# Two normalised tiles first in the prologue, most semaphore counts set by SP, and POOL's scaling kept away from two of DVE's operations

## The chip, the cores and the metric

One core of a Trainium2 chip runs the whole kernel. The metric is the device time of one execution in microseconds (us), the median of several runs. The engines are PE (TensorE, matmuls and transposes), DVE (VectorE), ACT (ScalarE), POOL (GpSimd) and SP (SyncE, which here issues DMAs and, after the change, sets semaphores). Each engine runs its own instructions in order and waits on semaphores for the others.

## The reference

The data are eight batches of 128 rows of 128 features, `x`, and eight of the same shape, `ctx_1024`, with one mask per batch. Four blocks follow each other, each added to `x`: a cross-attention with eight heads of 64 (keys from the context and from the rows, queries from the rows), a feed-forward net of three pairs of quantised layers with a low-rank addition, a second cross-attention with rotary embeddings, and a gated net with block-wise four-bit quantisation. The change touches the first attention and what prepares it, so this part is shown:

```python
x = layer_norm(x, ln_x_w, ln_x_b)                    # here x is ctx_1024: "context"
latents = layer_norm(latents, ln_l_w, ln_l_b)        # latents = layer norm of the rows
q = latents @ Wq
kv = jnp.concatenate([x, latents], axis=1) @ Wkv
k, v = jnp.split(kv, 2, axis=-1)
q, k, v = map(to_heads, (q, k, v))
q = l2norm(q) * q_scale
k = l2norm(k) * k_scale
sim = jnp.einsum('bhid,bhjd->bhij', q, k) * SCALE
attn = softmax(where(full_mask, sim, max_neg))
out = jnp.einsum('bhij,bhjd->bhid', attn, v)
return layer_norm(out.transpose(0, 2, 1, 3).reshape(b, m, INNER) @ Wo, ln_o_w, ln_o_b)
# of the net behind it, per layer: w = q.astype(float32) / 7.5 - 1.0, times a scale per 16 columns
```

## The kernel before

The order of all work is written out by hand, engine by engine. A tile t is one batch (0 to 7), and `par` is t modulo 2, the buffer it uses.

**Prologue.** DVE prepares mask rows and turned bias rows, PE transposes the 30 parameter rows, the turned bias rows and the mask into columns (`vcol`, `rbcol`, `maskcol`), then the eight weights of the second attention (`w1_s`, into `w1T`) and the six low-rank factors (`lb_rows`, into `lbT`), which ACT copies out. DVE takes means and variances of all eight context tiles and then of all eight tiles of rows (`bn_stats`, `bn_aggr`, `vpe`); POOL raises each set of eight to the power -1/2 (`rstd`). DVE then normalises (`cn` for the context, `xl` for the latents) tiles 0 and 1, dequantises the net's weights (`w_deq`, two operations of 128x768) and writes the mask rows.

**Projection loop** (`project`, `project_acts`, `project_vecs`). Per tile PE multiplies the transposed context by the keys' and values' halves of `wkv_s`, transposes the next tile's `cn` and `xl`, and multiplies the latents by `wq_s` and `wkv_s`: five products into five banks of PSUM. ACT squares three of them and copies the values; DVE copies three (`save_qk`, into `raw`) and sums the squares (`ssq`), and in between normalises tile t+2. POOL's `norms(t)` raises the 24 sums of a tile to the power -1/2 (`rn`), and `scale_qk(t)` multiplies queries and keys by them (`qkn`, 128x1536). POOL does `norms` 0 and 1, `scale_qk` 0 and 1, `norms` 2 to 6 in a row, `scale_qk(2)`, `norms(7)`, `scale_qk(3)`, and then adds a bias to all rows.

**Attention loop** (`attend0_mms`, `attend0`, `attend0_vecs`, `scale_qk`). Iteration t attends tile t and prepares tile t+1: PE transposes its scaled keys and queries, ACT copies them, DVE narrows them to bf16 (`narrow_q0`, twice `narrow_k0`), PE forms scores, DVE takes maxima (`maximum0`). In iterations 2 to 6 DVE also finishes the rows of tile t-2, the last step of which is `x_rows_normed`.

**Counts.** The waits count from two tiles before the first, so 57 semaphores must be raised at the start. PE does this ahead of its first transpose:

```python
for s, n in credits:
    pe.sem_inc(s, n)
pe.wait_ge(vchain, 1)
```

## Time and profile before

| | us |
|---|---|
| median of 3 runs | 323.97 (323.44 to 326.98) |
| the profiled execution, its own time | 324.49 |
| its span, first to last instruction | 322.5 |
| PE / DVE / ACT / POOL busy | 258.3 / 242.4 / 128.3 / 107.8 |
| mean granted TensorE clock | 0.919 |

The span is what the profile covers; 2.0 us of the execution's own time lie outside it. Busy times of engines overlap, so they don't add up. A view by time is needed to tell which engine's work ends last in each stage.

### The profile page before, as it was taken

The page shows a single profiled execution, that of the slowest core. Times are in us where ns is not written, and L with a number is a line of the kernel's source. Part 1 is how long each engine was busy: PE and PEld are TensorE (multiplying, and loading weights), DVE is VectorE, ACT ScalarE, POOL GpSimd, SP SyncE. Part 2 cuts the span into 40 slices and gives each one's busy share as a digit, 9 for nine tenths or more (in the row PEclk, how much of TensorE's full clock was granted, in tenths as well). Part 3 has the DMA queues.
Part 4 walks back from the last instruction along what each step waited for, and adds up shares of the span by engine and source line. Part 5 has one row for each costly group of instructions (what it writes and reads, how often), then busy time and mean ns, then how long its engine had stood idle before and what let it go on. Part 6 is the DMA issues. An engine that isn't in the chain of part 4 may idle for free.

```text
span 322.5 us, 5653 instructions
## 1 busy us (share of the span) xinstructions
PE 258.3 (80%) x1914; PEld 174.8 (54%) x1914; DVE 242.4 (75%) x613; ACT 128.3 (40%) x231; POOL 107.8 (33%) x84
## 2 busy tenths in 40 slices
PE   0469979987899999999779999765988863927945
PEld 0334434566788788888655555423655532515534
DVE  0677999755468778669979666897679878699792
ACT  0147868550514542453122244554456431411211
POOL 4214999994304315011242211252102221131110
PEclk9999999997899999999999999995799995885885
DMA  7900000000000000200000000000000000000001
GB/s 206 323 16 1 0 0 0 2 0 2 0 2 1 2 2 0 69 2 0 4 0 0 0 2 2 0 0 2 0 2 2 3 2 0 0 0 2 17 16 33
DMA packets 9682, 5.76 MB, mean 18 GB/s; under 512 B 2198, under 2 KB 9146, under 8 KB 9658
## 3 DMA queue, kind: packets, MB, share of 16 engines
q1 hardware_dynamic: 8576, 4.30, 5.1%
q10 hardware_dynamic: 1081, 1.14, 1.0%
q8 instruction: 15, 0.25, 0.3%
q14 instruction: 10, 0.07, 0.1%
HBM read 4.92 MB, written 0.52 MB: 17 GB/s over the span
## 4 chain that ended last, share of the span: by engine, by line
PE 58%; DVE 28%; issue 7%; ACT 3%; DMA 1%; POOL 1%; ACTq 1%; DVEq 0%
PE outs L1494 9%; DVE negmax L1134 4%; PE ring L1435 3%; PE scores L1477 3%; PE scores L1804 3%; PE scores L1393 3%; PE scores L1401 2%; PE outs L1414 2%; PE scores L1410 2%; PE scores L1395 2%; PE ring L1455 2%; PE scores L1610 2%; PE outs L1508 2%; DVE big L936 2%; DVE big L948 2%
## 5 line engine op out<-in xcount | busy, mean ns | idle before, releaser
L367 POOL TENSOR_TENSOR rn<-ssq,mhalf 128x24 f32 (+1 forms) x8 | 33.2, 4168 | 12.3 <-DVE ssq L841 12.2
L1494 PE MATMUL outs<-big,pe_room 128*128 128x96 f32 x256 | 35.5, 294 | 0.6 <-ACT pe_room L561 0.6
L1494 PEld LDWEIGHTS outs<-big,pe_room 128*128 128x128 f32 x256 | 32.8, 205 | 4.1 <-issue 2.1
L877 DVE TENSOR_REDUCE negmax<-ring 128x4 bf16<-128x1024 f32 x16 | 19.5, 1221 | 9.2 <-PE ring L1459 9.2
L371 POOL TENSOR_TENSOR qkn<-big,rn 128x1536 f32<-128x1536 f32 x8 | 22.1, 2762 | 9.3 <-PE ring L1435 9.1
L1134 DVE TENSOR_REDUCE negmax<-ring 128x4 bf16<-128x1024 f32 x16 | 19.5, 1220 | 3.7 <-PE ring L1688 3.6
L678 ACT ACTIVATE pe_room<-scores 128x1024 f32<-128x1024 f32 x16 | 15.5, 1021 | 16.1 <-PE scores L1711 16.1
L838 DVE COPY big<-scores 128x512 f32 (+1 forms) x24 | 16.4, 685 | 4.5 <-ACT pe_room L514 4.4
L428 POOL TENSOR_TENSOR rstd<-vpe,mhalf 128x4 f32<-128x4 f32 x8 | 8.1, 1010 | 28.7 <-DVE vpe L907 28.7
L1477 PEld LDWEIGHTS scores<-big 64*128 64x128 f32 x256 | 16.9, 189 | 0.4
L867 DVE CAST pe_room<-big 128x512 bf16<-128x512 f32 x16 | 10.0, 624 | 9.4 <-ACT big L549 7.4
L1477 PE MATMUL scores<-big 64*128 64x128 f32 x256 | 16.9, 272 | 0.0
L514 ACT ACTIVATE pe_room<-scores 128x512 f32<-128x512 f32 x24 | 14.4, 599 | 6.0 <-PE scores L1393 3.5
L555 ACT ACTIVATE big<-ring,kscol 128x512 f32<-128x512 f32 x8 | 5.5, 687 | 28.1 <-PE ring L1435 28.1
L841 DVE TENSOR_REDUCE ssq<-pe_room 128x512 f32 (+1 forms) x24 | 16.2, 676 | 0.0
L396 POOL TENSOR_TENSOR rstd<-vpe,mhalf 128x1 f32<-128x1 f32 (+1 forms) x8 | 4.4, 556 | 34.0 <-DVE vpe L961 34.0
L1435 PE MATMUL ring<-cst,qkn 128*128 128x128 f32 x96 | 14.4, 279 | 0.5 <-DVE mblk L885 0.3
L1804 PE MATMUL scores<-wguT,big 128*128 128x352 f32 x32 | 13.6, 582 | 0.7 <-ACT big L714 0.7
L448 POOL TENSOR_TENSOR rstd<-vpe,mhalf 128x1 f32<-128x1 f32 x8 | 4.5, 568 | 27.9 <-DVE vpe L1159 27.9
L1816 PE MATMUL ring<-cst,big 128*128 128x128 f32 (+1 forms) x24 | 4.8, 355 | 11.3 <-POOL big L343 8.8
L343 POOL TENSOR_TENSOR big<-big,sc 128x704 f32<-128x704 f32 (+2 forms) x5 | 7.4, 1470 | 18.1 <-DVE big L949 18.1
L902 DVE BATCH_NORM_STATS2 stat<-scores 128x6 f32<-128x128 f32 x32 | 7.1, 283 | 7.8 <-PE scores L1610 5.4
(264 smaller groups left out, 651.9 us busy)
## 6 DMA issues: line engine op xcount, KB each, us to landing
c_rows<-in_ctx SPq DMA_DIRECT2D x1, 512.0 KB, 4.8
x_rows<-in_x SPq DMA_DIRECT2D x1, 512.0 KB, 6.1
qkn<-in_w SPq DMA_DIRECT2D x1, 512.0 KB, 8.1
wkv_s<-in_wkv SPq DMA_DIRECT2D x1, 512.0 KB, 9.1
out_rows<-x_rows SPq DMA_DIRECT2D x8, 64.0 KB, 1.5
cst<-in_consts ACTq DMA_DIRECT2D x1, 454.0 KB, 7.4
bc<-in_vecs ACTq DMA_DIRECT2D x1, 384.0 KB, 7.0
qkn<-in_qweights SPq DMA_DIRECT2D x1, 384.0 KB, 7.3
```

The lines of the kernel that those rows point to most:

```text
L367: nc.gpsimd.tensor_tensor(rn[:, t, :], ssq[:, t, :], mhalf[:, :], ALU.pow).then_inc(normed, 1)
L371: nc.gpsimd.tensor_tensor(qkn[par][:, :, :].rearrange("p k (h d) -> p (k h) d", d=DH0), raw[:, t, :, :].rearrange("p k (h d) -> p (k h) d" ...
L514: nc.scalar.activation(sq[:, k * 512:(k + 1) * 512], banks[(2, 4, 5)[k]], ACT.Square)\
L678: nc.scalar.activation(probs1[t % 2][half], S[half][:, :], ACT.Exp).then_inc(C.expd, 1)
L838: nc.vector.tensor_copy(raw[:, t, k, :], banks[(2, 4, 5)[k]]).then_inc(copied, 1)
L841: nc.vector.tensor_reduce(ssq[:, t, k * H:(k + 1) * H], sq[:, k * 512:(k + 1) * 512].rearrange("p (h d) -> p h d", d=DH0), axis=AX.X, op=A ...
L877: nc.vector.tensor_reduce(negmax0[par][:, :].rearrange("p (e k) -> p e k", e=2)[:, :, 2 * g:2 * g + 2], ring[:, :].rearrange("p (e k n) -> ...
L1134: nc.vector.tensor_reduce(negmax1[par][:, :].rearrange("p (r c) -> p r c", r=4)[:, 2 * g:2 * g + 2, 0:2], ring[:, :].rearrange("p (r e n) ...
L1435: last = nc.tensor.transpose(R[which % 2][:, pair * P:(pair + 1) * P], qkn[par][:, (1, 0, 2)[which], pair * P:(pair + 1) * P], ident)
L1477: last = mm(S[half][:, e * 512 + pair * P:e * 512 + (pair + 1) * P], kT0[par][rows, pair, keys], qT0[par][rows, pair, :], start=False, sto ...
L1494: last = mm(O[h // 4][:, (h % 4) * VN:(h % 4 + 1) * VN], probs[half][:, e * PAIRS + pair, :], v0[:, t, half, h * V0:h * V0 + VN], start=(h ...
L1804: last = mm(banks[2 + 2 * (t % 2) + k][:, 0:FF], xqT[t // 4][:, (t % 4) * P:(t % 4 + 1) * P], wguT[:, k, :], start=True, stop=True)
```

## The change

1. **Prologue.** DVE takes the statistics of context tiles 0 and 1 and of row tiles 0 and 1 alone, POOL raises two values each time, and DVE normalises context tile 0, copies `vcol`, and normalises latents 0 and tile 1. The statistics of the other six tiles of each follow, with one power operation of 2x6 values; after them come the gate, the mask and the turned bias rows. PE transposes and projects the context of tile 0 before it transposes latents 0. The transposes of `w1_s` and `lb_rows`, `rb_rot` and `mask_f` go behind the projections of tiles 0 to 3, four at a time, through bank 7 (`preparations`, `prepared`). ACT now writes `maskrow`. The projection loops of PE and ACT are written out tile by tile.
2. **Loads.** On SP's queue `wkv_s` and `wq_s` come before `w1_s`, and the large constants and `bc` move from ACT's queue to SP's. `qw_i` has its own memory.
3. **Counts.** PE raises 9 semaphores; SP raises the other 48 after its loads are issued.
4. **Dequantising** moves from DVE to POOL, behind `scale_qk(1)`. The turned weights (`w1rot`) move to DVE's place ahead of tile 6.
5. **Attention.** `scale_qk(t)` for t of 3 and more also waits until DVE has narrowed tile t-2; `x_rows_normed` goes from between the two maxima to the end of the iteration.

```diff
-        def loop_sem(name, n=1):
+        late_credits = []
+        def loop_sem(name, n=1, late=True):
             s = sem(name)
-            credits.append((s, 2 * n))
+            (late_credits if late else credits).append((s, 2 * n))
             return s
...
             sp.dma_start(x_rows[:, :, :], x_src).then_inc(ld["x"], 16)
-            sp.dma_start(w1_s, w1.rearrange("m o i -> o m i")).then_inc(ld["w1"], 16)
-            sp.dma_start(lb_rows[:, :, :], lora_b.rearrange("l o r -> o l r")).then_inc(ld["lora"], 16)
             sp.dma_start(wkv_s[:, :], wkv).then_inc(ld["wkv"], 16)
             sp.dma_start(wq_s[:, :], wq).then_inc(ld["wq"], 16)
+            sp.dma_start(w1_s, w1.rearrange("m o i -> o m i")).then_inc(ld["w1"], 16)
+            sp.dma_start(cst[:, C_ROPE:NCONST], consts[:, C_ROPE:NCONST]).then_inc(ld["cst"], 16)
+            sp.dma_start(lb_rows[:, :, :], lora_b.rearrange("l o r -> o l r")).then_inc(ld["lora"], 16)
...
+            for s, n in late_credits:
+                sp.sem_inc(s, n)
             sp.wait_ge(w4_zero, 1)
...
             def scale_qk(t, par):
                 pool.wait_ge(A.xposed, count(t - 2, 2, 3))
+                if t >= 3:
+                    pool.wait_ge(A.lo_ready, count(t - 2, 2, 3))
...
             for t in range(2):
                 norms(t)
             pool.wait_ge(normed, count(1))
+            pool.wait_ge(prep_ps, 3)
             for t in range(2):
                 scale_qk(t, t)
+            pool.wait_ge(ld["ffn"], 32)
+            nc.gpsimd.tensor_scalar(w_deq, qw_i, 1.0 / 7.5, -1.0, ALU.mult, ALU.add).then_inc(w_deq_half, 1)
+            pool.wait_ge(w_deq_half, 1)
+            nc.gpsimd.tensor_tensor(w_deq.rearrange("p l (g c) -> p (l g) c", c=GROUP),
...
+            act.wait_ge(ld["mask"], 48)
+            mask_operand(0)
+            latent_operand(0, 0)
+            mask_operand(1)
+            for t in range(4):
+                project_acts(t, t % 2, True)
+                prepared(t)
...
+            first_stats(0, range(0, 2))
+            first_stats(1, range(0, 2))
+            dve.wait_ge(powed, 1)
+            normalize_context(0, 0).then_inc(c_ready, 2)
+            vector_columns()
             dve.wait_ge(powed, 2)
-            normalize(0, 0)
+            normalize_latents(0, 0)
             normalize(1, 1)
-            ffn_and_rotation_weights()
+            first_stats(0, range(2, B))
+            first_stats(1, range(2, B))
+            gate_column()
+            mask_and_bias_rows()
+            project_vecs(0, 0, True)
+            project_vecs(1, 1, True)
             attention_constants()
...
                 maximum0(t + 1, 1 - par, 0)
-                if behind >= 2:
-                    x_rows_normed(t - 2, par)
                 maximum0(t + 1, 1 - par, 1)
...
                 divide(A, t, 1, DH0)
+                if behind >= 2:
+                    x_rows_normed(t - 2, par)
...
             pe.wait_ge(prep_v, 1)
-            transposes(0, 0)
+            pe.wait_ge(c_ready, 2)
+            nc.tensor.transpose(R[0][:, 0:P], cn[:, 0, :], ident).then_inc(c_ready, 1)
             pe.wait_ge(ld["wkv"], 16)
+            project_context(0, 0)
+            pe.wait_ge(lnT_ready, count(0, 0, 2))
+            pe.wait_ge(ln_ready, count(0))
+            nc.tensor.transpose(R[0][:, P:2 * P], xl[:, 0, :], ident).then_inc(xposed, 1)
+            transposes(1, 1)
             pe.wait_ge(ld["wq"], 16)
-            pe.wait_ge(prep_a, 3)
-            with pe.Fori(0, B // 2 - 1) as i:
-                project(2 * i, 0)
-                project(2 * i + 1, 1)
+            project_queries(0, 0)
+            project_latents(0, 0)
+            preparations(0)
+            for t in range(1, 4):
+                project(t, t % 2)
+                preparations(t)
+            for t in range(4, B - 2):
+                project(t, t % 2)
```

PE at the start of the program, before the change. Names are outputs and inputs; in brackets are the semaphores waited for.

```order
L1363 MATMUL ring<-cst,vec_rows 128x30 [waits ld_vec,ld_ident,vchain]
L1364 MATMUL ring<-cst,rb_rot 128x4
L1365 MATMUL ring<-cst,mask_f 128x8
L1369 MATMUL scores<-cst,qkn 128x128 [waits ld_w1]
L1369 MATMUL scores<-cst,qkn 128x128 x7
L1373 MATMUL outs<-cst,lb_rows 32x128 [waits ld_lora]
L1373 MATMUL outs<-cst,lb_rows 32x128 x5
L1380 MATMUL ring<-cst,cn 128x128 [waits lnT_ready,ln_ready,prep_v]
L1381 MATMUL ring<-cst,xl 128x128
L1421 UNCONDITIONAL_BRANCH [waits prep_a,ld_wq,ld_wkv]
```

The same place with the change:

```order
L1418 MATMUL ring<-cst,vec_rows 128x30 [waits ld_vec,ld_ident]
L1479 MATMUL ring<-cst,cn 128x128 [waits c_ready,prep_v]
L1454 MATMUL scores<-wkv_s,cT 128x512 [waits copied,squared,lnT_ready,ld_wkv]
L1456 MATMUL scores<-wkv_s,cT 128x512 [waits v_saved]
L1484 MATMUL ring<-cst,xl 128x128 [waits ln_ready,lnT_ready]
L1441 MATMUL ring<-cst,cn 128x128 [waits lnT_ready,ln_ready]
L1442 MATMUL ring<-cst,xl 128x128
L1462 MATMUL scores<-wq_s,lT 128x512 [waits copied,squared,lnT_ready,ld_wq]
L1471 MATMUL scores<-wkv_s,lT 128x512 [waits squared,copied]
L1475 MATMUL outs<-wkv_s,lT 128x512 [waits v_saved]
L1427 MATMUL outs<-cst,qkn 128x128 [waits ld_w1]
L1427 MATMUL outs<-cst,qkn 128x128 x3
```

Sixteen transposes ahead of the first projection are gone from there; those of `w1_s` and `lb_rows` stand behind projections, four of them behind tile 0.

POOL in the projection loop, before:

```order
L367 TENSOR_TENSOR rn<-ssq,mhalf 128x24 [waits summed] x2
L371 TENSOR_TENSOR qkn<-big,rn 128x1536 [waits a0_xposed,normed]
L371 TENSOR_TENSOR qkn<-big,rn 128x1536 [waits a0_xposed]
L381 UNCONDITIONAL_BRANCH
L381 ISA
L367 ISA [waits summed]
L367 TENSOR_TENSOR rn<-ssq,mhalf 128x24
```

and with the change:

```order
L380 TENSOR_TENSOR rn<-ssq,mhalf 128x24 [waits summed] x2
L386 TENSOR_TENSOR qkn<-big,rn 128x1536 [waits a0_xposed,prep_ps,normed]
L386 TENSOR_TENSOR qkn<-big,rn 128x1536 [waits a0_xposed]
L398 TENSOR_SCALAR y_rows<-qw_i 128x768 [waits ld_ffn]
L400 TENSOR_TENSOR y_rows<-y_rows,qw_s 128x768 [waits w_deq_half]
L404 UNCONDITIONAL_BRANCH
L404 ISA
L380 ISA [waits summed]
L380 TENSOR_TENSOR rn<-ssq,mhalf 128x24
```

The two operations of dequantising stand directly behind the second scaling, ahead of `norms(2)`.

DVE in an iteration of the attention loop (tiles 2 to 5), before, from the step behind the second narrowing on (`x_rows_normed` is L986):

```order
L981 TENSOR_SCALAR vpe<-mv 128x1
L875 ISA
L876 REGISTER_ALU [waits a0_scored]
L877 TENSOR_REDUCE negmax<-ring 128x2x2 [waits a0_maxT]
L986 REGISTER_ALU [waits x_powed]
L986 TENSOR_SCALAR y_rows<-x_rows,mv,rstd 128x128
L875 REGISTER_ALU
L877 TENSOR_REDUCE negmax<-ring 128x2x2 [waits a0_maxT,a0_scored]
L891 ISA [waits a0_y_ready]
```

The end of such an iteration with the change:

```order
L941 TENSOR_TENSOR mblk<-ring,quad 128x512 [waits a0_shifted,a0_maxT]
L1013 BN_AGGR mv<-stat 128x2
L1016 REGISTER_ALU
L1017 ISA [waits y_moments]
L1017 TENSOR_SCALAR vpe<-mv 128x1
L947 REGISTER_ALU
L948 RECIPROCAL rden<-outs 128x4 [waits a0_mixed]
L951 TENSOR_TENSOR o_rows<-outs,rden 128x256 [waits a0_oT_ps,a0_rdend]
L1042 REGISTER_ALU [waits x_powed]
L1042 TENSOR_SCALAR y_rows<-x_rows,mv,rstd 128x128
L926 ISA
L927 ISA [waits a0_hi_ready]
```

`x_rows_normed` (now L1042) stands behind the second division and ahead of the next iteration's narrowing of the queries.

## Rows read from the trace of the kernel before

**Rows 1.** The page's busy time, share of the span, instructions.

```profile
PE 258.3 (80%) x1914; PEld 174.8 (54%) x1914; DVE 242.4 (75%) x613; ACT 128.3 (40%) x231; POOL 107.8 (33%) x84
```

**Rows 2.** The chain that ended last, 0 to 20 us: start, us, what.

```profile
8.20 1.46 issue
...
17.84 0.98 issue
```

**Rows 3.** Timeline of PE, 0 to 45 us: start, us, what, count, idle before.

```profile
9.67 0.28 PE L1363 MATMUL ring<-cst,vec_rows 30*128 30x30 f32 x1 [9.67 <-issue]
...
18.08 0.45 PE L1380 MATMUL ring<-cst,cn 128*128 128x128 f32 x1 [4.12 <-issue]
...
19.53 2.05 PE L1393 MATMUL scores<-wkv_s,cT 128*128 128x512 f32 x2 [0.79 <-ACT cT L499]
...
26.62 1.02 PE L1393 MATMUL scores<-wkv_s,cT 128*128 128x512 f32 x2
...
31.13 1.02 PE L1393 MATMUL scores<-wkv_s,cT 128*128 128x512 f32 x2
...
43.81 0.33 PE L1380 MATMUL ring<-cst,cn 128*128 128x128 f32 x1 [1.77 <-DVE xl L829]
```

**Rows 4.** Timeline of DVE, 10 to 45 us.

```profile
10.60 1.63 DVE L772 BATCH_NORM_STATS2 stat<-c_rows 128x6 f32<-128x128 f32 x8
12.27 0.64 DVE L775 BATCH_NORM_AGGREGATE mv<-stat 128x2 f32<-128x6 f32 x8
...
15.37 0.17 DVE L787 TENSOR_SCALAR vpe<-mv 128x8 f32<-128x8 f32 x1
...
17.37 0.35 DVE L827 TENSOR_SCALAR cn<-c_rows,mv,rstd 128x128 f32<-128x128 f32 x1 [1.58 <-POOL rstd L362]
...
40.78 2.65 DVE L827 TENSOR_SCALAR cn<-c_rows,mv,rstd 128x128 f32 x1
43.34 0.34 DVE L829 TENSOR_SCALAR xl<-x_rows,mv,rstd 128x128 f32 x1
```

**Rows 5.** Timeline of POOL, 13 to 80 us.

```profile
15.62 1.65 POOL L362 TENSOR_TENSOR rstd<-vpe,mhalf 128x8 f32<-128x8 f32 x1 [0.70 <-DVE vpe L787]
...
37.86 5.48 POOL L371 TENSOR_TENSOR qkn<-big,rn 128x1536 f32<-128x1536 f32 x2
43.30 20.72 POOL L367 TENSOR_TENSOR rn<-ssq,mhalf 128x24 f32 x5
...
71.12 2.76 POOL L371 TENSOR_TENSOR qkn<-big,rn 128x1536 f32<-128x1536 f32 x1
73.84 2.53 POOL L390 TENSOR_TENSOR x_rows<-x_rows,bc 128x1024 f32<-128x1024 f32 x1
```

**Rows 6.** Timeline of SP, 0 to 4 us: its DMA issues.

```profile
1.23 0.58 SPq L318 DMA_DIRECT2D x_rows<-in_x  x1
1.86 1.17 SPq L319 DMA_DIRECT2D qkn<-in_w  x1
```

**Rows 7.** The page's DMA issues: size, us from start of issue to landing.

```profile
x_rows<-in_x SPq DMA_DIRECT2D x1, 512.0 KB, 6.1
qkn<-in_w SPq DMA_DIRECT2D x1, 512.0 KB, 8.1
```

**Rows 8.** Timeline of DVE, 66 to 104 us.

```profile
71.97 2.20 DVE L867 CAST pe_room<-big 128x512 bf16<-128x512 f32 x1 [1.83 <-ACT big L549]
...
84.19 0.43 DVE L872 CAST pe_room<-big 128x512 bf16<-128x512 f32 x1 [0.78 <-ACT big L555]
...
86.72 1.81 DVE L867 CAST pe_room<-big 128x512 bf16<-128x512 f32 x1 [1.77 <-ACT big L549]
...
101.01 1.89 DVE L986 TENSOR_SCALAR y_rows<-x_rows,mv,rstd  x1
```

**Rows 9.** Timeline of PE at 74 us.

```profile
74.22 0.39 PE L1455 MATMUL ring<-maskrow,ones_bf 64*128 64x512 bf16 x2 [2.17 <-DVE pe_room L867]
```

**Rows 10.** The chain that ended last, 105 to 138 us.

```profile
116.56 0.66 PE ring L1435 x4
...
137.74 0.87 PE ring L1435 x8
```

More of the change, by code:

```diff
@@ L537, in _ @@
             act.wait_ge(prep_v, 1)
[L538 removed]
+            context_operand(0, 0)
             act.wait_ge(zeroed, 2)
[L540 to L542 removed]
+            act.wait_ge(ld["mask"], 48)
[5 more added lines that the diff above has]
+                prepared(t)
@@ L771, in _ @@
-            for t in range(B):
-                last = nc.vector.bn_stats(stat[:, t, :], c_rows[:, t, :])
-            link(last)
-            for t in range(B):
-                last = nc.vector.bn_aggr(mv[:, t, :], stat[:, t, :])
-            link(last)
-            nc.vector.tensor_scalar(vpe[:, 0:B], mv[:, 0:B, 1], EPS, None, ALU.add).then_inc(statd, 1)
-            dve.wait_ge(ld["x"], 16)
-            for t in range(B, 2 * B):
-                last = nc.vector.bn_stats(stat[:, t, :], x_rows[:, t - B, :])
@@ L782, in _ @@
-            link(last)
-            for t in range(B, 2 * B):
-                last = nc.vector.bn_aggr(mv[:, t, :], stat[:, t, :])
-            link(last)
-            nc.vector.tensor_scalar(vpe[:, B:2 * B], mv[:, B:2 * B, 1], 1.0 + EPS, EPS * EPS, ALU.mult, ALU.add)\
-                .then_inc(statd, 1)
-            dve.wait_ge(prep_a, 1)
-            link(nc.vector.tensor_scalar(gate[:, :], gate[:, :], 1.0, None, ALU.add))
-            nc.vector.reciprocal(gate[:, :], gate[:, :]).then_inc(prep_v, 1)
@@ L793, in _, with first_stats @@
-            dve.wait_ge(prep_v, 2)
+            def first_stats(k, tiles):
+                rows, at = ((c_rows, 0), (x_rows, B))[k]
+                dve.wait_ge(ld[("ctx", "x")[k]], 16)
+                for t in tiles:
+                    last = nc.vector.bn_stats(stat[:, at + t, :], rows[:, t, :])
+                link(last)
+                for t in tiles:
+                    last = nc.vector.bn_aggr(mv[:, at + t, :], stat[:, at + t, :])
+                link(last)
+                a, b = at + tiles[0], at + tiles[-1] + 1
+                if k == 0:
+                    last = nc.vector.tensor_scalar(vpe[:, a:b], mv[:, a:b, 1], EPS, None, ALU.add)
+                else:
+                    last = nc.vector.tensor_scalar(vpe[:, a:b], mv[:, a:b, 1], 1.0 + EPS, EPS * EPS, ALU.mult, ALU.add)
+                last.then_inc(statd, 1)
@@ new lines, in mask_and_bias_rows @@
+            def mask_and_bias_rows():
+                dve.wait_ge(ld["mask"], 48)
+                nc.vector.tensor_scalar(mask_f[:, :], mask_u8[:, :], MASKED, -MASKED, ALU.mult, ALU.add)
+                dve.wait_ge(ld["vec"], 32)
+                pairs = rb_rows[:, :].rearrange("p (i two) -> p i two", two=2)
+                rot = rb_rot[:, :].rearrange("p (i two) -> p i two", two=2)
+                nc.vector.tensor_scalar(rot[:, :, 0], pairs[:, :, 1], -1.0, None, ALU.mult)
+                nc.vector.tensor_copy(rot[:, :, 1], pairs[:, :, 0]).then_inc(prep_v, 1)
```

172 lines of the change are left out of this document (97 added, 75 removed).

## The prediction

> **What bounds the kernel now.** I read the page's busy times first, then the chain that ended last, then the timelines of the engines in the two stretches that the change touches. PE is busy for 80% of the span [rows 1], so what counts is when PE can start and where it stops. The reader is to see three things. First, PE's first instruction starts at 9.67 although DVE, the last that it waits for, was done at 8.2: the chain calls the 1.46 between them "issue" [rows 2, 3]. PE's queue holds 57 semaphore increments ahead of it, and these are not drawn. The first projection starts only at 19.53 [rows 3]. Second, from tile 1 to tile 2 PE runs from 26.62 to 31.13 without a gap, 4.51 per tile; the loop stops once, 1.77 at 43.81, for DVE's `xl` [rows 3]. Third, in the attention loop PE waits 2.17 at 74.22 for DVE's narrowing [rows 9].
>
> **The start of the first projection.** Increments: 9.67 less some 0.7 at which the queues start is about 9.0 for 57, an estimate of 0.16 each. Nine take 1.4, and PE is then free before the data come. SP's 48 take some 7.5 behind its loads; nobody needs them before POOL's first scaling at about 30, so they cost nothing. If they were late, POOL would wait, not PE.
>
> The rows `x` land at 1.23 + 6.1 = 7.3 [rows 6, 7]; the context, issued ahead of them, is earlier. DVE needed 1.63 + 0.64 and a short `vpe` for eight tiles [rows 4]; for two tiles a quarter of the first two, 0.57, with `vpe` and handovers about 0.95. So both statistics are done at 8.3. POOL's power took 1.65 for 8 values and 20.72/5 = 4.14 for 24 [rows 5], hence 0.16 per value and 0.7 for two; for the context that is over before 8.3. DVE normalises context 0 (0.35, rows 4) and copies two parameter columns (about 0.4): 9.1. From PE's transposes to the first projection it took 19.53 - 18.08 = 1.45 [rows 3]; with one transpose instead of two, 1.2. The projection starts at 10.4, if `wkv_s` is there. In its new place in the queue stood `w1_s`, equally large, which landed at 1.86 + 8.1 = 10.0 [rows 6, 7]. Gain at this point 9.1. Of the two bounds, 10.0 and the 14.6 or so at which `wkv_s` may have landed in its old place, I take 10.0, since the place and the size are the same.
>
> **Tile 0.** Before, from the first product of tile 0 to that of tile 1 were 26.62 - 19.53 = 7.1, within which the same product went from 2.05 to 1.02 [rows 3]. Now the transpose and copy of latents 0, about 0.9, lie in this stretch, and four transposes of `w1_s`, between 0.44 (0.11 each, rows 10: eight took 0.87) and 1.8 (0.45 for one, rows 3). So 8.7 to 8.9, and tile 1 starts at 19.3: gain 26.62 - 19.3 = **7.3**. If the slower rate lasted through tile 0, its last two products would cost 1.0 more each (2.05 against 1.02), and the gain would be 5.3. DVE's statistics of the other tiles, (1.63 + 0.64) x 0.75 x 2 and two handovers, 3.9, start at about 10.3 and end at 14.2, before ACT has squared the first product (about 16.7): they hide there. If the cover were gone they would cost all of it once.
>
> **Tiles 1 to 3** take 12 more transposes on PE, which is the bound there: 12 x 0.11 = **-1.3**. ACT's copies of them and the turned weights on DVE fit into the idle time that both have in a PE-bound tile: nothing. ACT now also writes two mask rows ahead of the first square, hidden by PE's tile 0.
>
> **The stall by POOL.** `cn` at 40.78 took 2.65 instead of 0.35 and ended with POOL's second scaling (37.86 + 5.48 = 43.34), and that is the 1.77 of PE [rows 3, 4, 5]. `xl` right behind it took 0.34 although POOL had begun `norms` at 43.30: only the long operations on rows block, not the powers [rows 4, 5]. Now two more of the long kind follow. Price of dequantising on POOL, which no row shows: 768 elements at the 1.8 ns of the scaling (2.76/1536) or the 2.47 of the bias add (2.53/1024) are 1.4 to 1.9 each [rows 5], so 2.8 to 3.8 for both; I take 3.2. POOL is then closed for 5.5 + 3.2 = 8.7 against a tile of 4.5 to 4.9: one or two pairs of normalisations fall into it. Each can cost PE between 0 and 2.3; together 0 to 4, against 1.77 before. The middle is what was lost before: net **0**, -2.3 to +1.8. DVE loses the two operations, but PE was the bound, so this gives nothing.
>
> The Trainium skill bears on this ("SBUF — State Buffer", section "Who interferes with whom"): GpSimd and a VectorE instruction in a 2-port mode exclude each other, and whoever issues first holds the pair "for the whole instruction; the other **fully blocks**". For the scaling the trace agrees (2.65 against 0.35); for a power of 4.1 it doesn't, as `xl` shows. By the rule alone the sum would be some 3 smaller.
>
> **The attention loop.** The narrowing at 71.97 took 2.20 and the one at 86.72 took 1.81, against 0.43 for one that POOL doesn't meet [rows 8]; the first began inside the scaling of tile 3 (71.12 to 73.88, rows 5). The new wait puts each scaling behind the narrowing, so both go: 1.77 and 1.38. PE waited 2.17 for the first [rows 9], so 0.4 stays there; for the second the next in line is PE's own transposes of the outputs. The scaling starts 1.3 later, but its result isn't used for another 20: no cost. `x_rows_normed` took 1.89 between the maxima [rows 8]; three iterations are like this, and each time PE's next transposes came late by 0.66 - 0.44 = 0.22 (the row with 0.66, against 0.87 for eight without it) [rows 10]: 0.66. After the change it meets no scaling, since that is over by then. In the last iteration it now lies on DVE's path to the quantisation: 0.27 lost. Sum 1.77 + 1.38 + 0.66 - 0.27 = **3.5**. Bounds: 2 if a scaling moved later meets the first narrowing of the next iteration, 3.8 if the 0.27 is hidden.
>
> **Sum.** 7.3 - 1.3 + 0 + 3.5 = 9.5. The profiled execution took 324.49, 0.5 more than the median: 324.49 - 9.5 = **315.0**, or 314.5 beside the median. I give 314.8.
>
> **Rivals.**
> - *The longer closed window of POOL stalls two normalisations in full.* For it: 8.7 against a tile of 4.9, and two operations back to back can hold `cn` and then `xl`. Against it: half a microsecond of slack each time. Costs 2 to 3.5 more: 317 to 318.5.
> - *The loads bound.* `wkv_s` lands nearer 14.6, or the slow rate lasts through tile 0. For it: four large loads still share the time up to 10. Against: the queue's order. Costs 1.5 to 4: 316.5 to 319.
> - *Powers block too,* as the scaling does. `norms` 0 and 1 would then cover the normalisations of tiles 3 and 4: 4.1 less the rest of their time and slack, about 3 in sum: 318. `xl` at 43.34 speaks against it. This is what the page of the Trainium skill above would make of it.
> - *More is won:* no normalisation falls into POOL's window (+1.8), and PE reaches its fast rate early: 312 to 313.
> - *The counts were not what held PE at 9.67* (the change doesn't do what it says there): PE's parameter transpose would stay at 9.67, the columns would be ready at 10.4 instead of 9.1, and 1.3 be lost: 316.
> - *Slower: dequantising is slow on POOL.* Behind `scale_qk(1)`, which ends at about 36, stand X of dequantising, five norms (20.7), a scaling, a norm (4.1), a scaling and the bias add: 69 + X [rows 5]. DVE waits for the bias add ahead of the iteration that began at 84.19 [rows 8], now some 76. Above X = 7 each further us is lost, and above X = 17 the whole gain is. The power's price, 0.16 per value, times 768 would be far over that; the scaling's is far under. At X = 25 it gives 332.
>
> **How the numbers follow.** The forecast (313 to 317) gets 0.58, POOL's stalls 0.14, the loads 0.07, powers 0.04, more won 0.10, the slower case 0.03, and 0.04 for gains lost in full somewhere that I don't see. The counts rival lies inside the forecast. The range 311.8 to 319.2 leaves out about 0.15. About 1% is what a measurement of this kernel can tell from no change, 320.7 to 327.2: faster 0.92, same 0.05, slower 0.03.
>
> **What would show it.** In the profile after: PE's first transpose before 8.5; the first projection at about 10.4 and tile 1 at about 19.3; tile 4 to tile 5 again at 4.5; dequantising on POOL 1.4 to 1.9 each; at most one or two `cn` or `xl` above 1 us; no narrowing above 0.5 and `x_rows_normed` at 0.34. I would be wrong first of all if the stretch of tile 0 were much longer than 9, or if something behind the attention loop waited for what was moved.

## The result

| | before | after |
|---|---|---|
| median, us | 323.71 (323.33 to 326.98, 4 runs) | 310.67 (309.86 to 311.74, 4 runs) |
| profiled execution, its own time / span | 324.49 / 322.5 | 309.86 / 308.1 |
| granted TensorE clock, mean | 0.919 | 0.926 |

The ratio is 0.9574, with an interval of 0.9527 to 0.9621: faster by 4.3%. The forecast was 314.8 with a range from 311.8 to 319.2. The direction was right and the size was not: the gain by the medians is 13.0 instead of 9.5, and the time lies 1.1 below the range. The two profiled executions are 14.6 apart, since that of the changed kernel is the fastest of its four and that of the kernel before lies 0.8 above its median. Ratios leave out an execution that took over 1.5% more than the fastest of the same kernel: 318.46 in experiment 3 and 316.17 in experiment 5.

### The profile page after: what moved, and what is told of

The parts are those of the page before. It is cut to its first block, busy times and chain, and to the rows that moved or that the text cites. A ratio compares the mean times of both kernels' runs of the same rounds, so it can differ in the third digit from the quotient of the medians.

```text
span 308.1 us, 5543 instructions
## 1 busy us (share of the span) xinstructions
PE 252.7 (82%) x1914; PEld 170.5 (55%) x1914; DVE 232.3 (75%) x609; ACT 129.7 (42%) x235; POOL 110.2 (36%) x87
## 4 chain that ended last, share of the span: by engine, by line
PE 54%; DVE 30%; issue 7%; ACT 4%; DMA 2%; POOL 1%; ACTq 1%; DVEq 0%
PE outs L1565 8%; DVE negmax L1190 4%; PE scores L1548 4%; PE ring L1506 3%; PE scores L1876 3%; DMA gate<-in_gating 2%; PE ring L1526 2%; PE outs L1579 2%; PE scores L1454 2%; DVE big L992 2%; DVE big L1004 2%; PE scores L1652 2%; PE outs L1711 2%; DVE am L988 2%; PE scores L1456 2%
## 5 line engine op out<-in xcount | busy, mean ns | idle before, releaser
L1565 PE MATMUL outs<-big,pe_room 128*128 128x96 f32 x256 | 32.8, 280 | 0.8 <-ACT pe_room L611 0.6
L1565 PEld LDWEIGHTS outs<-big,pe_room 128*128 128x128 f32 x256 | 30.3, 191 | 4.2 <-ACT pe_room L611 2.3
L881 DVE COPY big<-scores 128x512 f32<-128x512 f32 (+1 forms) x24 | 16.4, 683 | 4.0 <-ACT pe_room L544 3.9
L884 DVE TENSOR_REDUCE ssq<-pe_room 128x8 f32<-128x512 f32 (+1 forms) x24 | 16.2, 674 | 0.0
L419 POOL TENSOR_TENSOR rstd<-vpe,mhalf 128x1 f32<-128x1 f32 (+1 forms) x8 | 4.5, 568 | 29.5 <-DVE vpe L1017 29.5
L1506 PE MATMUL ring<-cst,qkn 128*128 128x128 f32 x96 | 13.7, 277 | 0.3 <-DVE mblk L941 0.3
L923 DVE CAST pe_room<-big 128x512 bf16<-128x512 f32 x16 | 6.8, 427 | 8.7 <-ACT big L599 6.8
L424 POOL TENSOR_TENSOR rstd<-vpe,mhalf 128x1 f32<-128x1 f32 (+1 forms) x8 | 4.4, 552 | 24.7 <-DVE vpe L1037 24.7
```

Source lines behind the costliest of these rows:

```text
L881: nc.vector.tensor_copy(raw[:, t, k, :], banks[(2, 4, 5)[k]]).then_inc(copied, 1)
L884: nc.vector.tensor_reduce(ssq[:, t, k * H:(k + 1) * H], sq[:, k * 512:(k + 1) * 512].rearrange("p (h d) -> p h d", d=DH0), axis=AX.X, op=A ...
L1506: last = nc.tensor.transpose(R[which % 2][:, pair * P:(pair + 1) * P], qkn[par][:, (1, 0, 2)[which], pair * P:(pair + 1) * P], ident)
L1565: last = mm(O[h // 4][:, (h % 4) * VN:(h % 4 + 1) * VN], probs[half][:, e * PAIRS + pair, :], v0[:, t, half, h * V0:h * V0 + VN], start=(h ...
```

## The profile after

The page's busy times, as in [rows 1]:

```profile
PE 252.7 (82%) x1914; PEld 170.5 (55%) x1914; DVE 232.3 (75%) x609; ACT 129.7 (42%) x235; POOL 110.2 (36%) x87
```

PE executes the same 1914 instructions and is busy 5.6 less. No wait that was removed can do that, because a waiting engine isn't busy: some instructions themselves must have become shorter. Part of that was intended: the eight transposes of `w1_s` took 1.97 at the start of the kernel before, and four of them now take 0.60. The rest is the first hint of what the prediction missed.

The chain that ended last, from the start of the program, answers to [rows 2]. Columns: start, us, what.

```profile
3.33 6.25 DMA gate<-in_gating
...
9.72 0.45 ACT cT L526
```

PE in the prologue answers to [rows 3]. Columns: start, us, what, count, in brackets idle time before and its releaser.

```profile
7.16 0.28 PE L1418 MATMUL ring<-cst,vec_rows 30*128 30x30 f32 x1 [7.16 <-DMA rb_rows<-in_ropebias]
...
8.54 0.47 PE L1479 MATMUL ring<-cst,cn 128*128 128x128 f32 x1 [1.10 <-DVE kscol L824]
10.26 2.05 PE L1454 MATMUL scores<-wkv_s,cT 128*128 128x512 f32 x2 [1.25 <-ACT cT L526]
...
14.55 1.10 PE L1462 MATMUL scores<-wq_s,lT 128*128 128x512 f32 x2 [0.38 <-issue]
...
17.64 1.02 PE L1454 MATMUL scores<-wkv_s,cT 128*128 128x512 f32 x2
...
35.83 0.33 PE L1441 MATMUL ring<-cst,cn 128*128 128x128 f32 x1 [0.73 <-DVE xl L872]
```

The first instruction now waits for data, not for the queue. The first projection starts at 10.26, where the forecast had 10.4. What stands last before it is no longer anything of the change: a transfer of the small `gate` column, for which ACT waits until 9.6, with the copy of `cT` queued behind it. Tile 1 starts at 17.64, earlier than the 19.3 that was expected. In the middle of the loop 0.73 is lost instead of 1.77.

DVE and POOL in the loop answer to [rows 4, 5]; DVE first.

```profile
23.27 0.34 DVE L868 TENSOR_SCALAR cn<-c_rows,mv,rstd 128x128 f32<-128x128 f32 x1
...
33.11 1.87 DVE L868 TENSOR_SCALAR cn<-c_rows,mv,rstd 128x128 f32 x1
34.90 0.88 DVE L872 TENSOR_SCALAR xl<-x_rows,mv,rstd 128x128 f32 x1
```

```profile
21.05 8.29 POOL L380 TENSOR_TENSOR rn<-ssq,mhalf 128x24 f32<-128x24 f32 x2 [5.22 <-DVE ssq L884]
29.42 5.48 POOL L386 TENSOR_TENSOR qkn<-big,rn 128x1536 f32<-128x1536 f32 x2
34.86 0.84 POOL L398 TENSOR_SCALAR y_rows<-qw_i 128x768 f32<-128x768 int32 x1
35.78 1.50 POOL L400 TENSOR_TENSOR y_rows<-y_rows,qw_s 128x768 f32<-128x768 f32 x1
...
64.84 2.76 POOL L386 TENSOR_TENSOR qkn<-big,rn 128x1536 f32<-128x1536 f32 x1
```

Dequantising costs 0.84 and 1.50, together 2.34, where 2.8 to 3.8 was the bound. One pair of normalisations meets POOL's long operations: `cn` at 33.11 ends with the second scaling, `xl` behind it with the first operation of dequantising. `cn` at 23.27, inside the two powers, took 0.34. The rule of the Trainium skill ("SBUF — State Buffer", section "Who interferes with whom"), by which the powers too would have blocked it, is again not what the trace shows for them; for the scaling and the first operation of dequantising it agrees (1.87 and 0.88 against 0.34).

The narrowings and `x_rows_normed` in the attention loop answer to [rows 8]:

```profile
63.88 0.43 DVE L923 CAST pe_room<-big 128x512 bf16<-128x512 f32 x1 [1.83 <-ACT big L599]
...
73.85 0.43 DVE L923 CAST pe_room<-big 128x512 bf16<-128x512 f32 x1 [1.76 <-ACT big L599]
...
91.87 0.34 DVE L1042 TENSOR_SCALAR y_rows<-x_rows,mv,rstd  x1
```

PE behind the first of them answers to [rows 9]:

```profile
64.36 0.39 PE L1526 MATMUL ring<-maskrow,ones_bf 64*128 64x512 bf16 x2 [0.40 <-DVE pe_room L923]
...
66.86 2.02 PE L1565 MATMUL outs<-big,pe_room 128*128 128x96 f32 x16
...
68.78 1.08 PE L1565 MATMUL outs<-big,pe_room 128*128 128x96 f32 x8
```

The same place of the kernel before, rows that the prediction did not look at:

```profile
77.15 3.73 PE L1494 MATMUL outs<-big,pe_room 128*128 128x96 f32 x16
...
80.77 1.97 PE L1494 MATMUL outs<-big,pe_room 128*128 128x96 f32 x8
...
91.66 2.02 PE L1494 MATMUL outs<-big,pe_room 128*128 128x96 f32 x16
```

The same 24 matmuls take 5.70 before and 3.10 after, and in the next iteration of the kernel before the first 16 take 2.02 as well. Stretches of two microseconds of the kernel before show the granted clock at that time (the column behind the engines' busy times, then DMA share and GB/s):

```profile
74.00:76.00 2.00, 1.67 (x14) 1.18 (x14) 1.27 (x2) 0.00 (x0) 2.00 (x1) 0.95 0.04 8
76.00:78.00 2.00, 1.82 (x10) 1.14 (x11) 0.84 (x2) 0.00 (x0) 0.37 (x1) 0.50 0.00 0
...
82.00:84.00 2.00, 2.00 (x20) 1.81 (x20) 0.61 (x2) 0.69 (x2) 0.00 (x0) 0.85 0.00 0
```

The clock is 0.5 (1.2 GHz instead of 2.4) for some 6.8 us, from about 1.6 us behind the end of PE's wait of 2.17 for the blocked narrowing. In the changed kernel it is 1.00 throughout this stage.

**Where the time went.** Start of the same work in both traces, and the gain gathered up to it:

| place | before | after | gain | forecast |
|---|---|---|---|---|
| first projection | 19.53 | 10.26 | 9.27 | 9.1 |
| tile 1 | 26.62 | 17.64 | 8.98 | 7.3 |
| eight transposes of `qkn` ahead of iteration 0 | 58.81 | 50.72 | 8.09 | 6.0 |
| same ahead of iteration 1 | 82.53 | 69.70 | 12.83 | 7.8 |
| iteration 2 | 94.49 | 80.27 | 14.22 | 9.1 |
| iteration 6 | 137.57 | 122.52 | 15.05 | 9.8 |
| last transpose before the quantised net | 167.74 | 152.95 | 14.79 | 9.5 |

Of the 5.1 by which the profiled execution (309.86) beats the forecast for it (315.0), 2.97 arise in iteration 0 and 1.5 in tile 0.

## The experiments

Two theories stood against each other for iteration 0. By the first (C) the wait of 2.17 makes the clock fall, and removing the wait gives back 1.77 and 3.0 more. By the second (L) only the waits count, and the low clock at that place is a chance of that execution; the later expectations call this claim about the chance theory P. Ratios are to the kernel before on the same chip. The changed kernel's 310.67 was not timed beside the experiments, so a difference from it of 1 or 2 us is told by the traces and not by the medians.

**1. Without POOL's new wait**, all else as changed:

```diff
-                if t >= 3:
-                    pool.wait_ge(A.lo_ready, count(t - 2, 2, 3))
```

> The changed kernel without the new wait of scale_qk on the narrowing; nothing else differs. Theory C (a stall of PE above about 2 us is followed by a lower granted clock, and that costs again): the narrowing near 64 us takes about 2.2, PE idles about 2.2 there, the granted clock falls to about 0.5 within the next 10 us, and the kernel is slower than the changed one by 1.8 + 3.0 for this stall and 1.4 for the next, some 6 us: 316.5 to 317. Rival L (a stall costs its length alone, and the extra gain came from elsewhere): slower by 1.8 + 1.4 = 3.2: about 314.

Measured: 312.38 (311.06 to 312.9), ratio 0.963 (0.9558 to 0.9701), 1.7 above the changed kernel by the medians and 1.2 by the profiled spans. Both theories missed, and DVE and POOL show why:

```profile
64.04 0.43 DVE L921 CAST pe_room<-big 128x512 bf16<-128x512 f32 x1 [1.83 <-ACT big L597]
...
74.00 1.82 DVE L921 CAST pe_room<-big 128x512 bf16<-128x512 f32 x1 [1.75 <-ACT big L597]
```

```profile
65.00 2.76 POOL L384 TENSOR_TENSOR qkn<-big,rn 128x1536 f32<-128x1536 f32 x1
...
72.78 2.76 POOL L384 TENSOR_TENSOR qkn<-big,rn 128x1536 f32<-128x1536 f32 x1 [2.71 <-PE ring L1504]
```

The scaling of tile 3 starts at 65.00 by itself, after the narrowing. Against the kernel before, the narrowing has moved 7.9 earlier and the scaling only 6.1, so POOL comes too late to meet it. POOL works almost without a gap from the first scaling on, and the 2.3 of dequantising that now lie in this chain are more than the difference: dequantising itself moves the scaling off the narrowing (14 bears this out). In this kernel the wait is worth only the second narrowing: 1.38 of idle PE in iteration 1.

**2. The kernel before with this wait alone:**

```diff
                 pool.wait_ge(A.xposed, count(t - 2, 2, 3))
+                if t >= 3:
+                    pool.wait_ge(A.lo_ready, count(t - 2, 2, 3))
```

> The kernel before with only the new wait of scale_qk on the narrowing. Theory C: faster than before by about 6.1 (1.8 + 1.4 of stalls, 3.0 of clock): about 317.6, with iteration 0 of the attention loop 10.4 long instead of 15.1. Rival L: faster by 3.2, about 320.5, iteration 0 near 13.3.

Measured: 319.07 (318.22 to 320.27) against 324.71, ratio 0.9835 (0.9758 to 0.9911): 5.6 for two lines. PE in iteration 0:

```profile
71.59 0.39 PE L1457 MATMUL ring<-maskrow,ones_bf 64*128 64x512 bf16 x2 [0.40 <-DVE pe_room L869]
...
74.09 2.02 PE L1496 MATMUL outs<-big,pe_room 128*128 128x96 f32 x16
...
76.00 1.08 PE L1496 MATMUL outs<-big,pe_room 128*128 128x96 f32 x8
```

The wait is 0.40, the 24 matmuls take 3.10 again, and from the eight transposes to the next eight are 18.97 instead of 23.72. The two waits alone, 1.77 and 1.38, explain 3.2 of the 5.6. The median lies between what C and L expected and its interval holds both; the trace, where the clock stays at 1.00 and the matmuls are back at 3.10, speaks for C. Iterations 0 and 1 are 6.1 shorter together, as C has it. A low stretch from 152 to 160, which the trace of the kernel before does not have, costs part of that again: its matmuls of L1576 took 3.57 where the same eight before took 1.99.

**3. The prologue alone**, both edits of the attention loop undone:

```diff
-                if t >= 3:
-                    pool.wait_ge(A.lo_ready, count(t - 2, 2, 3))
...
                 maximum0(t + 1, 1 - par, 0)
+                if behind >= 2:
+                    x_rows_normed(t - 2, par)
...
                 divide(A, t, 1, DH0)
-                if behind >= 2:
-                    x_rows_normed(t - 2, par)
```

> The changed kernel with both edits of the attention loop undone (no wait on the narrowing, x_rows_normed between the maxima). If the prologue is worth what its stage boundaries show (8.1 at the start of the attention loop), the kernel takes 323.7 - 8.1 = 315.6 by theory L and C alike if the stall at iteration 0 is as before with its clock; if the stall here is another one (POOL stands otherwise), up to 6 less. Slower than the changed kernel by about 6.1 + 0.5 by theory C, 3.2 + 0.5 by rival L.

Measured: 313.13 (311.53 to 318.46), ratio 0.9635 (0.9535 to 0.9734). In iteration 0 no narrowing is blocked and the clock stays at 1.00; the narrowing of iteration 1 took 1.81. Experiments 2 and 3 gain 1.65% and 3.65%, 5.3% together, where the whole change gains 4.3%. The intervals are too wide to tell these sums apart, but the traces do: each of the two alone removes the stall of iteration 0 and the slow stretch behind it, which can be won only once.

**4. `x_rows_normed` back between the maxima:**

```diff
                 maximum0(t + 1, 1 - par, 0)
+                if behind >= 2:
+                    x_rows_normed(t - 2, par)
                 maximum0(t + 1, 1 - par, 1)
...
                 divide(A, t, 1, DH0)
-                if behind >= 2:
-                    x_rows_normed(t - 2, par)
```

> The changed kernel with x_rows_normed back between the two maxima; the new wait stays. Slower by 0.4 to 0.8 if each of three to four iterations is 0.22 to 0.29 longer and 0.27 is won back at the end; the operation at L986's place takes 1.9 in three iterations. If it made no difference, all of the attention loop's gain is the wait's.

Measured: 312.32 (310.4 to 312.4), ratio 0.9622 (0.9553 to 0.9692). DVE:

```profile
97.78 1.96 DVE L1042 TENSOR_SCALAR y_rows<-x_rows,mv,rstd  x1
```

It meets the scaling again, and three iterations are 0.27 longer each (10.82 to 10.84 against 10.56), 0.8 in all. Its profiled span is 308.6 against 308.1; the 1.65 between the medians is more than the traces account for, and the intervals of the two ratios overlap.

**5 to 8. The stall put back by DVE.** If C holds, a wait of PE at the same place, made by other work, must bring the fall back. DVE sums unused columns of a weight ahead of the second narrowing of iteration 0:

```diff
+                if behind == 0:
+                    nc.vector.tensor_reduce(spare[:, 0:1], wkv_s[:, 0:1024], axis=AX.X, op=ALU.add)
+                    ...
                 narrow_k0(t + 1, 1 - par, 1)
```

The widths were 1024, 1024, 320 (half), 1024 three times and 128 (full, run twice as 5 and 7), and 1024 five times (long).

> The changed kernel with four reductions on DVE (1024, 1024, 1024 and 128 columns, into memory that nobody reads) ahead of the second narrowing of keys in iteration 0: about 3.5 of work, of which 1.8 lies in DVE's idle time, so PE idles about 2.1 there instead of 0.4. POOL has no part in it. Theory C: the granted clock falls afterwards as it did before the change, and the kernel is slower by 1.7 + 3.0 = 4.7. Rival L: slower by 1.7.

> The same with 2.7 of reductions, so that PE idles about 1.3. If the clock's fall depends on how long PE idles: slower by 0.9 alone, clock as in the changed kernel. If it falls after any added stall: slower by 3.9. Rival L: 0.9.

> The changed kernel with the full delay on DVE, profiled once more. Its first profile had the granted clock at 0.5 from 68 to 75, behind a stall of 2.05. Theory C: again, the stretch between the two groups of eight transposes takes 23.6. Theory P: mostly not, 20.6 (18.98 and 1.65).

> The changed kernel with five reductions of 1024 columns, so that PE idles about 4.2 in iteration 0. Theory C: the clock falls for certain behind this stall; the stretch takes 18.98 + 3.9 + 3.0 = 25.9. Theory P: 22.9.

| | PE's wait | clock behind it | iteration 0 | time, us |
|---|---|---|---|---|
| changed kernel | 0.40 | 1.00 | 18.98 | 310.67 |
| half (6) | 1.12 | 1.00 | 19.69 | 310.66 (309.57 to 312.82) |
| full (5) | 2.05 | 0.50 | 23.60 | 312.61 (311.41 to 316.17) |
| full (7) | 2.04 | 1.00 | 20.62 | 311.17, one run |
| long (8) | 4.10 | 0.50 | 26.61 | 318.89, one run |

The profiled execution of 5, 316.17, is the slowest of its five, and the ratio (0.9598, 0.9528 to 0.9668) is that of the others. Its trace has a second low stretch, from 150 to 157, beside the one in iteration 0. 5 and 7 are the same program with the same wait; PE in 5 and then in 7:

```profile
66.04 0.39 PE L1532 MATMUL ring<-maskrow,ones_bf 64*128 64x512 bf16 x2 [2.05 <-DVE pe_room L924]
...
68.97 3.73 PE L1571 MATMUL outs<-big,pe_room 128*128 128x96 f32 x16
```

```profile
66.10 0.39 PE L1532 MATMUL ring<-maskrow,ones_bf 64*128 64x512 bf16 x2 [2.04 <-DVE pe_room L924]
...
68.59 2.02 PE L1571 MATMUL outs<-big,pe_room 128*128 128x96 f32 x16
```

The fall costs 23.60 - 20.62 = 2.98, the 2.97 of the ladder. The other four runs of 5 have a median of 312.5; the added wait alone makes 310.7 + 1.6 = 312.3, so most of them probably went without the fall, but no trace shows it. With 4.10 the clock fell already within the wait and stayed low longer. PE, and then the two microseconds ahead of the end of the wait; the clock is back at 0.89 between 80 and 82:

```profile
68.65 0.61 PE L1533 MATMUL ring<-maskrow,ones_bf 64*128 64x512 bf16 x2 [4.10 <-DVE pe_room L924]
...
72.53 3.73 PE L1572 MATMUL outs<-big,pe_room 128*128 128x96 f32 x16
```

```profile
66.00:68.00 2.00, 0.00 (x0) 0.00 (x0) 2.00 (x3) 0.00 (x0) 0.00 (x0) 0.70 0.00 0
```

So a fall can come behind a wait made by other work, with POOL having no part in it, and the price is as C had it. C in its plain form ("a wait of 2 us makes the clock fall") is too strong: one of two did.

**9, 10. The kernel before, twice more**, unchanged, to see whether its low stretch is a chance.

> The kernel before, unchanged, profiled once more. Theory C (the stall of about 2.1 of PE near 72 brings the lower granted clock behind it): a granted clock near 0.5 for 6 to 7 us starting within 4 us of the stall's end, and the stretch from the eight transposes at about 58.8 to those at about 82.5 takes 23.7. Theory P (the clock falls from time to time, wherever it happens to be, and the first profile had it there by chance): the fall is elsewhere or absent before 150, and the stretch takes 20.8.

> The same once more, with the same two forecasts: 23.7 for the stretch by theory C, 20.8 by theory P.

Measured: 324.8 and 324.69. Both show a wait of 2.17 (at 74.39 and 74.35), a low clock from 76 to 83, and 23.73 and 23.72 for the stretch. The first of them:

```profile
76.00:78.00 2.00, 1.71 (x10) 0.97 (x10) 0.84 (x2) 0.00 (x0) 0.53 (x1) 0.58 0.00 0
```

Three of three profiled executions of this kernel have it, at the same place and for the same time, and all ten traces in which the wait there is 0.39 or 0.40 keep the clock at 1.00 in iteration 0. A chance of one execution, as L has it, is very unlikely. Without the fall an execution would take about 324.5 - 3.0 = 321.5, and of 13 runs of this kernel timed beside experiment 5 the lowest took 322.7; that fits, but executions differ by other low stretches too, so it proves nothing by itself.

**11. The counts alone, in the kernel before:** 48 of them by SP behind its loads.

```diff
+            for s, n in late_credits:
+                sp.sem_inc(s, n)
             sp.wait_ge(w4_zero, 1)
```

> The kernel before, in which SP sets the 48 late counts after its loads and PE only 9. If the counts held PE at 9.67: PE's first transpose at about 8.3, all of the prologue behind it 1.2 to 1.4 earlier, but the first projection only if the loads allow it (wkv_s lands by 14.6, so they do): faster than before by 1.0 to 1.4. If they didn't hold it: same as before, first transpose at 9.67.

Measured: 323.40 (321.31 to 325.45, 10 runs), ratio 0.9964 (0.9922 to 1.0006): no difference that can be told, although PE starts earlier:

```profile
8.10 0.31 PE L1366 MATMUL ring<-cst,vec_rows 30*128 30x30 f32 x1 [8.10 <-DVE rb_rot L763]
...
17.99 2.04 PE L1396 MATMUL scores<-wkv_s,cT 128*128 128x512 f32 x2 [0.80 <-ACT cT L502]
...
67.73 2.10 PE L1438 MATMUL ring<-cst,qkn 128*128 128x128 f32 x8
...
75.38 0.39 PE L1458 MATMUL ring<-maskrow,ones_bf 64*128 64x512 bf16 x2 [1.97 <-DVE pe_room L870]
...
77.88 2.02 PE L1497 MATMUL outs<-big,pe_room 128*128 128x96 f32 x16
```

The first projection starts 1.5 earlier, and little of that reaches the end. This trace has low clock from 43.6 to 47, behind a wait of 1.76, and none behind the wait of 1.97 at 75.38. It also has low clock from 67.5 to 71, where eight transposes took 2.10 instead of 1.04, and that stretch stands behind no wait: the timeline shows none of PE since the one that ended at 42.33. So a wait is not the only thing behind which the clock falls.

**12. The counts back on PE, in the changed kernel:**

```diff
-            for s, n in credits:
+            for s, n in credits + late_credits:
                 pe.sem_inc(s, n)
...
-            for s, n in late_credits:
-                sp.sem_inc(s, n)
```

> The changed kernel with all 57 counts on PE again. PE's first transpose at about 9.6 instead of 7.16, the first projection at about 11.9 instead of 10.26: slower by 1.3 to 2.5. If PE starts at 7.2 all the same, the counts were not the cause.

Measured: 312.34 (311.5 to 313.56), ratio 0.9616 (0.9544 to 0.9688).

```profile
9.65 0.28 PE L1416 MATMUL ring<-cst,vec_rows 30*128 30x30 f32 x1 [9.65 <-issue]
...
11.53 2.04 PE L1452 MATMUL scores<-wkv_s,cT 128*128 128x512 f32 x2 [0.65 <-ACT cT L524]
```

PE's first instruction is at 9.65, as in [rows 3], and the first projection 1.27 later than in the changed kernel. The rival by which the counts were not what held PE is out.

**13. The gate's exponential later.** ACT loads the table for the exponential with an operation on one column and takes `gate` behind the first copy.

```diff
-            act.wait_ge(ld["gate"], 16)
-            nc.scalar.activation(gate[:, :], gate[:, :], ACT.Exp, scale=-1.0).then_inc(prep_a, 1)
+            act.wait_ge(zeroed, 1)
+            nc.scalar.activation(spare[:, 0:1], mhalf[:, 0:1], ACT.Exp)
...
             context_operand(0, 0)
+            act.wait_ge(ld["gate"], 16)
+            nc.scalar.activation(gate[:, :], gate[:, :], ACT.Exp, scale=-1.0).then_inc(prep_a, 1)
```

> The changed kernel, in which ACT copies the first transposed context before it waits for the load of the gate (its exponential comes behind that copy; a one-element exponential ahead keeps the table loaded). In the changed kernel ACT waits for that load until 9.61 although PE's transpose ended at 9.01. If the load was the last thing the first projection waits for, it starts at about 9.7 instead of 10.26: faster by 0.4 to 0.6. If PE's slow first products merely start earlier and its rate rises at the same moment (about 13.7), less than 0.3 is left.

Measured: 310.01 (309.62 to 310.46), ratio 0.9556 (0.9504 to 0.9608). PE:

```profile
9.83 2.04 PE L1457 MATMUL scores<-wkv_s,cT 128*128 128x512 f32 x2 [0.65 <-ACT cT L527]
...
14.39 1.77 PE L1465 MATMUL scores<-wq_s,lT 128*128 128x512 f32 x2 [0.17 <-issue]
```

The transfer of `gate` did hold the first projection: it starts 0.43 earlier than in the changed kernel, and earlier than in all ten traces that leave the gate and the counts as they are (10.16 to 10.65). In this execution the slow rate lasted longer (1.77 for the queries against 1.10), and tile 1 starts at 18.15, later than in the changed kernel.

**14. Dequantising in the gap** behind the power of 2x6 values, where POOL is idle.

```diff
                                     by_source(mhalf[:, 0:2 * B - 4]), ALU.pow).then_inc(powed, 1)
+            pool.wait_ge(ld["ffn"], 32)
+            nc.gpsimd.tensor_scalar(w_deq, qw_i, 1.0 / 7.5, -1.0, ALU.mult, ALU.add).then_inc(w_deq_half, 1)
+            ...
```

> The changed kernel with dequantising on POOL behind the powers of the first statistics (15.8 to about 18.2), where POOL idles until 21.05, instead of behind the second scaling. POOL's closed window shrinks from 7.8 to 5.5 and norms 2 to 6 start 2.4 earlier. If dequantising is what held xl after cn (0.88, PE idle 0.73): the stall goes from 0.73 to between 0 and 0.5, and the gain is 0.3 to 0.7. Against it: with POOL 2.4 earlier the scaling of tile 2 or the norm ahead of the third moves; the new wait keeps the third off the narrowing, so no loss is expected there. If the qweights load is late (14.7), nothing changes.

Measured: 310.63 (309.62 to 311.31), ratio 0.956 (0.9507 to 0.9614). DVE:

```profile
33.63 1.90 DVE L868 TENSOR_SCALAR cn<-c_rows,mv,rstd 128x128 f32 x1
35.45 0.33 DVE L872 TENSOR_SCALAR xl<-x_rows,mv,rstd 128x128 f32 x1
```

PE's wait behind them (at 35.84) is 0.22 instead of 0.73. Of the 0.73, dequantising right behind the scalings made 0.51, too little to see in the median. The scaling of tile 3:

```profile
64.45 2.76 POOL L393 TENSOR_TENSOR qkn<-big,rn 128x1536 f32<-128x1536 f32 x1 [1.37 <-DVE pe_room L923]
```

With dequantising out of its chain POOL is ready at 63.08, ahead of the first narrowing, and waits 1.37 for it. Here the new wait is what keeps the two apart, so its worth depends on where dequantising stands. This trace also has low clock from 145 to 151, behind waits of PE of 1.29 and 0.69; the trace of the changed kernel has the same two waits there and no fall.

**15. Transposes of the identity on PE** into an unused bank ahead of the first projection, 15 in all, to raise its rate earlier.

```diff
+            for k in range(9):
+                nc.tensor.transpose(banks[7][:, (k % 4) * P:(k % 4 + 1) * P], ident, ident)
             pe.wait_ge(ld["vec"], 32)
...
```

> The changed kernel with 15 transposes of the identity into a free bank on PE: nine ahead of the parameter transpose, three ahead of the first context transpose, three behind it, none of them read. If PE's rate rises some time after it has been kept busy, the first context products take 1.0 for two instead of 2.05 and tile 1 starts up to 1.7 earlier (16.0 instead of 17.6). If the rate is tied to something else (data, time since the start), it rises at 13.7 all the same and the kernel takes what the changed one takes, or 0.3 more.

Measured: 310.66 (310.16 to 311.49), ratio 0.9577 (0.9524 to 0.963).

```profile
4.54 2.18 PE L1418 MATMUL outs<-cst 128*128 128x128 f32 x9 [4.54 <-DMA cst<-in_consts]
...
10.21 2.05 PE L1456 MATMUL scores<-wkv_s,cT 128*128 128x512 f32 x2 [0.25 <-issue]
```

The first two matmuls take 2.05 as before, the next two 1.91. In this kernel the idea failed.

**16. 13, 14 and 15 together.**

> The three edits together: gate_later, deq_early and pe_busy_early. If they add up: 0.5 + 0.5 + 1.5 = 2.5 faster than the changed kernel, about 308. If DVE becomes the bound in tile 0 (it sums and copies from 16.2 on), only half of the last term stays: about 309.

Measured: 308.77 (308.16 to 310.82, 6 runs), ratio 0.953 (0.9485 to 0.9575), the lowest of all kernels, 1.9 below the changed one by the medians. The two were not timed side by side, and the intervals of their ratios overlap. In its trace the first projection starts at 9.95, tile 1 at 16.77 (0.87 earlier), and the transposes ahead of iteration 0 at 49.34 (1.38 earlier); its span is 306.6 against 308.1. The second pair of matmuls took 1.19 there, the shortest of all traces. Whether that is due to the 15 transposes or to chance, one trace can't tell.

## Why the prediction was wrong

**The start of the first projection: right in size, partly by luck.** 9.27 against 9.1. The counts held PE, as 12 shows, and `wkv_s` landed at 1.85 + 6.7 = 8.6, ahead of need. But two errors cancel here: the parameter columns were ready at 8.5 instead of 9.1, and from the transpose of the context (8.54) to the projection it took 1.7 instead of 1.2. What stands last in between, ACT's wait for the transfer of `gate`, was not foreseen; it costs about 0.4 (13).

**Tile 0: mis-sized.** Forecast 8.7 to 8.9 long, measured 7.38. Its own terms, 7.1 + 0.9 and four transposes at 0.44 to 1.8, give 8.4 to 9.8; why 8.7 to 8.9 was taken is not said. The latents' transpose and copy cost some 0.3, not 0.9: from the first product to the queries are 4.29 now, 3.97 before. The four transposes cost 0.44, the lower of the two bounds. The rest is the slow rate, which here ended a little sooner. Over the kernels with this prologue tile 0 took 6.82 to 8.32, so this term can't be forecast closer than about 1.5. The lower range end should have carried that; the prediction allowed it only upward, as "the slow rate lasts".

**Tiles 1 to 3 and POOL's window: close, 0.4 too dear.** Twelve transposes and a first wait of 0.31 in tile 1 make these three tiles 1.95 longer together, and the tile with the stall is 1.04 shorter (0.73 instead of the 1.77 at which it was left). The two add to -0.9 against -1.3. "Tile 4 to tile 5 again at 4.5" missed, at 5.57: the stall falls into this tile.

**The attention loop: the failed step.** The prediction wrote "1.77 and 1.38" for the two narrowings and 0.66 for `x_rows_normed`, and took each as time in which PE waits. The second is exact (iteration 1: 1.39), the third measured 0.83, and the loss of 0.27 at the end measured 0.26. The first was 4.74 instead of 1.77, so the sum of this part is 6.7 instead of 3.5. The missing 2.97 is the low clock behind the wait of 2.17, and it stood in the trace of before: the matmuls of L1494 at 3.73 for 16 where later iterations have 2.0. The price of a wait was read from the wait's own bracket, and the eight microseconds behind it were not read. The rival "more is won" named two other causes and stopped at 312. That removing a wait of PE can also remove a fall of the clock was a term put at nothing without a reason.

**Where the gain came from** was also put down wrongly in one respect. The prediction credited the first narrowing to the new wait. Experiments 1 and 3 show that the other edits alone already remove that stall, since they move PE and DVE further ahead than POOL, which now has the dequantising in its chain (1, 14). With both edits in place the sum is the same, so the time doesn't show this error.

**The rivals.** POOL's closed window did stall a pair (1.87 and 0.88), but PE lost 0.73, not 3.5 or more. The loads did not bound: `wkv_s` was there before `cT`. Powers didn't block (`cn` at 23.27: 0.34). Dequantising on POOL took 2.34, far below the 7 from which its queue would have been late. "More is won" is what happened, but by another cause than the two that it named, and beyond its bound of 312.

**What stays open.** In iteration 0 a fall came behind three of three waits of 2.17, one of two of 2.05 and the one of 4.10, and none behind 1.12 or 0.40; in iteration 1 there was none behind 1.38. What decides it stays open: in 11 a wait of 1.97 had none behind it, one of 1.76 elsewhere did, and one fall stands behind no wait. Chance has a part: four of the eighteen traces (2, 5, 14 and 15) have a low stretch between 144 and 160, with the waits of PE there that the others have without it. So the 3.0 is what this fall took from these executions of the kernel before, and not a fixed price of a wait of 2 us.

## What to carry to other kernels

Where PE waits for a microsecond or two, read the instructions behind the wait as well and compare their duration with the same line elsewhere: the price of a wait can be more than its bracket. When two edits are to remove the same wait, try each alone, since only one of them may be doing it; here two lines on POOL's queue brought 5.6 by themselves in the old kernel and 1 to 2 in the new one, and where they stand idle another edit may be doing their work by accident, as dequantising did. Before taking a long job to another engine, look for its idle gap: the same dequantising costs PE 0.5 behind the scalings and nothing in the gap ahead of them.
